# Cross-attention over 32 batches: the order of score and maximum matmuls, the first and last slots, and the layout in DRAM

## What was changed

In every step the score matmuls are issued ahead of the maximum matmuls. In the last batch the odd steps write their scores into `max_ps`, and its normalisation runs on VectorE. At the start one of the four fills of the stack's fourth row group is issued before slots -2 and -1, the others behind these; ScalarE makes the high parts of batch 0. In DRAM x, x transposed, ctx transposed and the result lie so that a partition reads or writes one run of 2 KB where it had two of 1 KB; the host arranges the arrays, and the weights likewise.

```diff
+        def scores_of(b, s):
+            return max_ps if isinstance(b, int) and b == B - 1 and s % 2 else score_ps
...
-                sp.dma_start(xc_raw[par][:, 0], x_t[b].rearrange("(k p) s -> p k s", p=P)).then_inc(xc_in[par], 16)
+                sp.dma_start(xc_raw[par][:, 0], x_t[b]).then_inc(xc_in[par], 16)
...
-            for r4 in range(RING):
+
+            def fill_fourth(r4, landed):
                 sp.dma_start(stack[r4][PLACE_ROWS - 1:P:PLACE_ROWS].rearrange("p l a m s -> p l a (m s)").bitcast(F32),
-                             fourth).then_inc(fourth_in, 16)
-            for n in range(FIRST_SLOT, LOOP_FROM):
+                             fourth).then_inc(landed, 16)
+
+            fill_fourth(0, fourth_first_in)
+            slot(FIRST_SLOT, FIRST_SLOT % RING)
+            slot(FIRST_SLOT + 1, (FIRST_SLOT + 1) % RING)
+            for r4 in range(1, RING):
+                fill_fourth(r4, fourth_in)
+            for n in range(FIRST_SLOT + 2, LOOP_FROM):
                 slot(n, n % RING)
...
-                wait(pe, exp_done, PAIRS * b + s)
+                dst = scores_of(b, s)
+                if isinstance(b, int) and b == B - 1 and s > 0:
+
+                    pe.wait_ge(max_done, PAIRS * B)
+                    pe.wait_ge(exp_done, PAIRS * b + s - 1)
+                else:
+                    wait(pe, exp_done, PAIRS * b + s)
...
                 for s in range(PAIRS):
+                    if live(n - 1):
+                        scores(n - 1, (r4 - 1) % RING, s)
                     if live(n):
                         maxima(n, r4, s)
-                    if live(n - 1):
-                        scores(n - 1, (r4 - 1) % RING, s)
...
             nc.scalar.preload_act_table_set("natural_log_exp_and_others")
+            for a in range(2):
+                act.wait_ge(xc_in[0] if a else x_first_in, 16)
+                nc.scalar.copy(xc_hi[0][:, a], xc_raw[0][:, a]).then_inc(xc_hi_done, 1)
...
+            def normalise_last():
+                b, bp = B - 1, (B - 1) % 2
+                dve.wait_ge(rstd_done, B)
+
+                dve.wait_ge(stored[bp], 8 * (b - bp))
+                for t in range(KT):
+                    nc.vector.tensor_scalar(normed[bp][:, t, :], z[bp][:, t, :], mean_var[bp][:, t, 0:1],
+                                            rstd[bp][:, t:t + 1], ALU.subtract, ALU.mult).then_inc(norm_done, 1)
+                dve.wait_ge(norm_done, KT * B)
+                nc.vector.tensor_tensor(normed[bp][:, :, :], normed[bp][:, :, :],
+                                        row_params[:, 1, :].unsqueeze(1).broadcast_to([P, KT, D]), ALU.mult).then_inc(gamma_done, 1)
+                dve.wait_ge(gamma_done, B)
+                nc.vector.tensor_tensor(normed[bp][:, :, :], normed[bp][:, :, :],
+                                        row_params[:, 2, :].unsqueeze(1).broadcast_to([P, KT, D]), ALU.add).then_inc(beta_done, 1)
...
+    def by_partition(a):
+        return a.reshape(a.shape[0], KT, P, a.shape[2]).transpose(0, 2, 1, 3)
```

More of the change, by code:

```diff
@@ L133, in xattn_kernel @@
         weights_split, consts_done, ones_set = sem("weights_split"), sem("consts_done"), sem("ones_set")
-        fourth_set, rows_cleared = sem("fourth_set"), [sem(f"rows_cleared{p}") for p in range(2)]
+        fourth_set, fourth_first_in = sem("fourth_set"), sem("fourth_first_in")
+        rows_cleared = [sem(f"rows_cleared{p}") for p in range(2)]
         bias_prod, bias_out_done = sem("bias_prod"), sem("bias_out_done")
@@ L164, in load_xc @@
                 wait(sp, xc_lo_done, 2 * (b - 1))
-                sp.dma_start(xc_raw[par][:, 0], x_t[b].rearrange("(k p) s -> p k s", p=P)).then_inc(xc_in[par], 16)
-                sp.dma_start(xc_raw[par][:, 1], c_t[b].rearrange("(k p) s -> p k s", p=P)).then_inc(xc_in[par], 16)
+                sp.dma_start(xc_raw[par][:, 0], x_t[b]).then_inc(xc_in[par], 16)
+                sp.dma_start(xc_raw[par][:, 1], c_t[b]).then_inc(xc_in[par], 16)
             def fill_stack(b, r4):
@@ L225, in slot @@
                     wait(sp, z_done, n - 3)
-                    sp.dma_start(x_in[r4 % 2][:, :, :], x[n - 2].rearrange("(t p) d -> p t d", p=P)
+                    sp.dma_start(x_in[r4 % 2][:, :, :], x[n - 2]
                                  ).then_inc(x_in_loaded[r4 % 2], 16)
@@ L229, in slot @@
                     sp.wait_ge(beta_done, n - 4)
-                    sp.dma_start(out[n - 5].rearrange("(t p) d -> p t d", p=P), normed[(r4 - 5) % 2][:, :, :]
+                    sp.dma_start(out[n - 5], normed[(r4 - 5) % 2][:, :, :]
                                  ).then_inc(stored[(r4 - 5) % 2], 16)
@@ L239, in slot @@
                     fill_stack(n + 2, (r4 + 2) % RING)
[L241 to L244, removed]
+            sp.dma_start(xc_raw[0][:, 0], x_t[0]).then_inc(x_first_in, 16)
+            sp.dma_start(w_raw[:, :, 0:2, :], w[:, :, 0:2, :]).then_inc(weights_in, 16)
+            sp.dma_start(xc_raw[0][:, 1], c_t[0]).then_inc(xc_in[0], 16)
             sp.dma_start(bias_qk[:, :], b_q_k).then_inc(consts_in, 16)
-            sp.dma_start(w_raw[:, :, 2:4, :], w_rows[:, :, 2:4, :]).then_inc(weights_rest_in, 16)
+            sp.dma_start(w_raw[:, :, 2:4, :], w[:, :, 2:4, :]).then_inc(weights_rest_in, 16)
             load_xc(1, 1)
@@ L363, in scores @@
                         rows = slice(HALF * side, HALF * (side + 1))
-                        mm = nc.tensor.matmul(score_ps[:, side, t, :], stack[r4][rows, pl, 1, m, t * P:(t + 1) * P],
+                        mm = nc.tensor.matmul(dst[:, side, t, :], stack[r4][rows, pl, 1, m, t * P:(t + 1) * P],
                                               stack[r4][rows, pl, 0, m, :], start=True, stop=True)
@@ L409, in _ @@
             slot(-1, RING - 1)
-            pe.wait_ge(fourth_in, 16 * RING)
+            pe.wait_ge(fourth_first_in, 16)
             slot(0, 0)
             bias_product()
+            pe.wait_ge(fourth_in, 16 * (RING - 1))
             for n in range(1, LOOP_FROM):
@@ L471, in exponentials @@
                 nc.scalar.activation(probs[:, p0:p0 + 2].rearrange("p h t s -> p (h t s)"),
-                                     score_ps[:, :, :, :].rearrange("p e t s -> p (e t s)"),
+                                     scores_of(b, s)[:, :, :, :].rearrange("p e t s -> p (e t s)"),
                                      ACT.Exp, scale=SCALE).then_inc(exp_done, 1)
@@ L607, in _ @@
             slots(dve, slot, output_bias)
+            dve.wait_ge(beta_done, B - 1)
+            normalise_last()
         @block.gpsimd
@@ L611, in split_xc @@
             def split_xc(b, bp, a):
-                if isinstance(b, int) and b == 0:
-                    pool.wait_ge(xc_in[0] if a else x_first_in, 16)
-                else:
+                if not (isinstance(b, int) and b == 0):
                     pool.wait_ge(xc_in[bp], 16 * (b - bp) + 32 - 16 * (1 - bp))
@@ L623, in split_xc @@
                     wait(pool, v_full, b - 1)
-                nc.gpsimd.tensor_tensor(xc_hi[bp][:, a], xc_raw[bp][:, a],
-                                        one_col[:, :].unsqueeze(2).broadcast_to([P, KT, S]),
-                                        ALU.mult).then_inc(xc_hi_done, 1)
+                if not (isinstance(b, int) and b == 0):
+                    nc.gpsimd.tensor_tensor(xc_hi[bp][:, a], xc_raw[bp][:, a],
+                                            one_col[:, :].unsqueeze(2).broadcast_to([P, KT, S]),
+                                            ALU.mult).then_inc(xc_hi_done, 1)
                 pool.wait_ge(xc_hi_done, 2 * b + a + 1)
@@ L662, in slot @@
             def slot(n, r4):
+                norm = live(n - 4) and not (isinstance(n, int) and n - 4 == B - 1)
                 later = live(n + 3) and not (isinstance(n, int) and n + 3 < 2)
@@ L668, in slot @@
                     scale_context(n - 3, (r4 - 3) % RING)
-                if live(n - 4):
+                if norm:
                     before_norm(n - 4, r4)
@@ L703 @@
     b_q_k = np.stack([b_qkv[a * D:(a + 1) * D][order][m * P:(m + 1) * P] for m in range(KT) for a in range(2)], axis=1)
+    def by_partition(a):
+        return a.reshape(a.shape[0], KT, P, a.shape[2]).transpose(0, 2, 1, 3)
     arrays = {
-        "x_t": x.transpose(0, 2, 1), "c_t": c.transpose(0, 2, 1), "x": x, "w": w, "b_q_k": b_q_k, "b_v": b_qkv[2 * D:][rows_of_context].reshape(KT, P).T,
+        "x_t": by_partition(x.transpose(0, 2, 1)), "c_t": by_partition(c.transpose(0, 2, 1)), "x": by_partition(x),
+        "w": w.reshape(KT, P, 4, D).transpose(1, 0, 2, 3), "b_q_k": b_q_k, "b_v": b_qkv[2 * D:][rows_of_context].reshape(KT, P).T,
         "rows": np.stack([np.asarray(L0_xattn_b_o), np.asarray(L0_xattn_ln_gamma), np.asarray(L0_xattn_ln_beta)]),
@@ L713 @@
     args.append(nc.dram_tensor("inverses", (2, GH, 2, KT * S), F32, kind="Internal").ap())
-    args.append(nc.dram_tensor("out", (B, S, D), F32, kind="ExternalOutput").ap())
```

(4 more changed lines are left out.)

## What the kernel has to compute

```python
Q = query @ Wq.T + bq; K = kv @ Wk.T + bk; V = kv @ Wv.T + bv   # each split in 16 heads
scores = einsum('bhqd,bhkd->bhqk', Q, K) / np.sqrt(16)
context = einsum('bhqk,bhkd->bhqd', softmax(scores), V)
y = context @ W_o.T + b_o + query
out = (y - mean(y)) / sqrt(var(y) + 1e-5) * ln_gamma + ln_beta
```

## The kernel as it stood

| What | Value |
|---|---|
| median time | 637.2 us |
| the profiled execution's own time; its span | 637.08 us; 635.3 us |
| busy: PE / DVE / ACT / POOL | 545.2 / 474.6 / 415.5 / 392.7 us |
| L506 DVE row_max, x256 | 312.9 us, mean 1222 ns |
| L471 ACT probs, x256 | 262.3 us, mean 1025 ns |
| L352 PE max_ps, x1024, idle before | 46.7 us, 35.1 of it until row_max L506 |
| L364 PE score_ps, x1024, idle before | 7.9 us, 4.0 of it until the DMA of neg_max |
| L646 POOL normed, x64 | mean 1240 ns |
| L541 DVE addition of 128x512, x32 | mean 692 ns |
| granted TensorE clock, 80 to 560 us | 1.00 |
| granted TensorE clock, 16 to 32 and 32 to 48 us | 0.83, 0.64 |

### Profiler output for the unedited kernel

One profiled execution on the slowest core, in us unless ns is written; L12 is line 12 of the kernel. 1 busy time (PEld: TensorE's weight loads), 2 busy tenths in 40 slices (PEclk: granted clock), 3 DMA queues, 4 the chain that ended last, 5 costly groups with the idle time before them and its releaser, 6 DMA issues.

```text
span 635.3 us, 16095 instructions
## 1 busy us (share of the span) xinstructions
PE 545.2 (86%) x5764; PEld 399.8 (63%) x5764; DVE 474.6 (75%) x683; ACT 415.5 (65%) x705; POOL 392.7 (62%) x327
## 2 busy tenths in 40 slices
PE   2478889999999999999999999999999999987731
PEld 3366666766766766666767667667667767644421
DVE  7156678888887888888888888888888887876431
ACT  1214677777777777777777777767777777765720
POOL 6233143676766767777666666667776766443577
PEclk9867899999999999999999999999999999988975
DMA  7934356666666666666655666566666655552230
GB/s 203 248 142 135 117 178 179 182 169 184 181 180 206 185 180 180 193 196 197 182 162 177 188 198 199 173 178 191 195 193 192 165 167 169 154 167 71 71 101 34
DMA packets 79088, 107.37 MB, mean 169 GB/s; under 512 B 15452, under 2 KB 49372, under 8 KB 78924
## 3 DMA queue, kind: packets, MB, share of 16 engines
q1 hardware_dynamic: 79052, 106.89, 57.4%
HBM read 35.06 MB, written 8.91 MB: 69 GB/s over the span
## 4 chain that ended last, share of the span: by engine, by line
PE 27%; SPq 26%; DVE 18%; DMA 13%; issue 8%; ACT 6%; POOL 1%; POOLq 0%; ACTq 0%; DVEq 0%
DVE row_max L506 13%; PE max_ps L352 8%; PE bank_c L279 8%; DMA inverses<-inv_sum 6%; SPq L173 5%; DMA stack<-neg_max 4%; SPq L184 4%; PE score_ps L364 4%; SPq L196 4%; ACT probs L471 3%; PE bank_b L279 3%; SPq L178 3%; SPq L190 2%; PE ctx_ps L338 2%; SPq L211 2%
## 5 line engine op out<-in xcount | busy, mean ns | idle before, releaser
L506 DVE TENSOR_REDUCE row_max<-max_ps 128x4 f32<-128x1024 f32 x256 | 312.9, 1222 | 79.0 <-PE max_ps L352 76.3
L471 ACT ACTIVATE probs<-score_ps 128x1024 f32<-128x1024 f32 x256 | 262.3, 1025 | 106.0 <-PE score_ps L364 105.4
L352 PE MATMUL max_ps<-stack 63*128 63x256 f32 x1024 | 132.4, 338 | 46.7 <-DVE row_max L506 35.1
L352 PEld LDWEIGHTS max_ps<-stack 63*128 63x128 f32 x1024 | 78.8, 190 | 126.2 <-DVE row_max L506 94.3
L338 PE MATMUL ctx_ps<-probs,v_ones 128*32 128x256 f32 x2048 | 139.7, 391 | 0.0
L634 POOL TENSOR_TENSOR x_in<-x_in,bias_out 128x512 f32<-128x512 f32 x32 | 41.2, 1287 | 149.4 <-ACT rstd L466 149.4
L364 PE MATMUL score_ps<-stack 64*128 64x256 f32 x1024 | 106.4, 286 | 7.9 <-DMA stack<-neg_max 4.0
L624 POOL TENSOR_TENSOR xc_hi<-xc_raw,one_col 128x512 fp32r<-128x512 f32 x62 | 65.2, 1052 | 59.2 <-DMA xc_raw<-in_c_t 38.4
L364 PEld LDWEIGHTS score_ps<-stack 64*128 64x128 f32 x1024 | 80.7, 190 | 13.5 <-DMA stack<-neg_max 7.5
L628 POOL TENSOR_TENSOR xc_lo<-xc_raw,xc_hi 128x512 fp32r<-128x512 f32 x62 | 80.2, 1293 | 4.9
L338 PEld LDWEIGHTS ctx_ps<-probs,v_ones 128*32 128x32 f32 x2048 | 53.9, 110 | 40.2 <-issue 1.4
(11 more groups left out here) (57 smaller groups left out, 933.6 us busy)
## 6 DMA issues: line engine op xcount, KB each, us to landing
stack<-qk_parts SPq DMA_DIRECT2D x96, 512.0 KB, 5.6
xc_raw<-in_x_t SPq DMA_DIRECT2D x32, 256.0 KB, 2.8
xc_raw<-in_c_t SPq DMA_DIRECT2D x32, 256.0 KB, 3.1
context<-ctx_t SPq DMA_DIRECT2D x128, 64.0 KB, 2.4
x_in<-in_x SPq DMA_DIRECT2D x32, 256.0 KB, 3.9
inv_rows<-inverses SPq DMA_DIRECT2D x64, 128.0 KB
out<-normed SPq DMA_DIRECT2D x32, 256.0 KB, 4.0
stack<-probs SPq DMA_DIRECT2D x4, 512.0 KB, 9.4
```

The costliest lines, as they stand in the source:

```text
L352: mm = nc.tensor.matmul(max_ps[:, side, t, :], stack[r4][rows, pl, 0, m, t * P:(t + 1) * P], stack[r4][rows, pl, 1, m, :], start=True, sto ...
L471: nc.scalar.activation(probs[:, p0:p0 + 2].rearrange("p h t s -> p (h t s)"), score_ps[:, :, :, :].rearrange("p e t s -> p (e t s)"), ACT. ...
L506: nc.vector.tensor_reduce(row_max[m][:, :, :, pl].rearrange("p t e -> p e t"), max_ps[:, :, :, :], AX.X, ALU.max).then_inc(max_done, 1)
```

## A guess before measuring

TensorE was taken to set the pace in the middle. From 637.2 us, 4 for the middle, 6 for the ramp, 4 for the last batch and 3 for the last normalisation gave 620 us, 8 times in 10 between 608 and 628.

## On the chip

The edit saved 2.8% of the run time.

The changed kernel takes 619.61 us, the median of four runs (617.36 to 620.42), beside 637.18 us before: a ratio of 0.9715 with a 95% interval of 0.9663 to 0.9767. Its profiled execution took 617.36 us, with a span of 615.5 us. Executions that ran disturbed, over 1.5% longer than the fastest of their kernel beside them, count in no ratio, clock range or spread here, and as the profiled one of the kernel with only the new end was such a one, only its last stretches are read. Each trace is one execution.

The account below looks back on a forecast made before the run.

Parts of the forecast that it names:

- the start: Ramp: with one fill ahead, the stack of batch 0 lands near 25 us instead of 31.6, saving 6 us.
- ScalarE's share in the splits of batch 0: Ramp: ScalarE's splits bring perhaps 0.5 us more, beside the 6 us of the earlier stack.
- The middle: Steady slots: scores first removes the step-1 wait, step 7 keeps its wait; net 0.1 to 0.15 us a slot, about 4 us.
- The prediction's two times for such a place: Step 2: ScalarE's exponential ends at 302.04, scores that come first would start at 302.01, so they wait.
- The last batch: Drain: two buffers leave the exponential's 1.03 us of about 1.62 us a pair; 0.55 us over seven pairs, 4 us.
- The last normalisation: Drain: 5.0 us on GpSimd becomes about 2.1 on VectorE, 3 us less.
- The layout: DRAM arrays: the longer runs were counted as nothing.
- The feared outcome: Middle: scores-first waits of 0.6 us a slot, 18 us, eat the ends' 13, giving 642 us; no separate chance given.

## Review

### Why the prediction was right, and which steps were not

The measured 619.6 us lies by the predicted 620, but two terms of the sum were wrong, and a gain that was not in it made up for them. Of the 19.8 us by which the profiled span fell, 7.5 lie before the first exponential, 7.2 in the two batches at the start and the three ahead of the last one, about 6 of these by TensorE's clock, 4.2 in the last batch and what follows it, and 1.0 in the middle.

**The main cause: the start.** Before, one queue issued four fills of the stack's fourth row group and the loads of batch 2 ahead of the first stack, so that this DMA was begun at 24.04 us though Q and K were ready at 18.33. With three of the fills put behind it (one fill and the loads of batch 2 still go ahead), it is begun at 17.00 us and TensorE's first maximum matmuls start at 24.73 in place of 31.77. ScalarE's share in the splits of batch 0 was to bring perhaps 0.5 us: Q and K are ready at 16.81, just before the queue is free at 16.96, but what ScalarE brought was not measured by itself. The prediction counted 6 us for the earlier stack and had it land near 25 us; it landed at 24.60, the first maxima start 7.0 us earlier and the first exponential 7.5. With the new start alone in the kernel before, the first maxima start 7.25 us earlier, and the ratio is 0.9797 (0.9732 to 0.9863), the lowest of any part of the change, which as a whole has 0.9715; in its trace 3.2 us are TensorE's clock at the end, below.

**The middle: the step that failed.** The prediction took the scores-first order to win 4 us in the steady slots: of the waits for VectorE's maxima at steps 1 and 7 the first would go, for much smaller waits on the exponential, and the second would stay. The wait for VectorE between 100 and 540 us fell from 18.3 us to nothing that the list of waits shows. But waits for ScalarE's exponential took 17.9 us, and those for the DMA of the maxima went from 4.0 to 5.0. By step, in these some 25 slots: 7.0 us at step 1 and 0.8 at step 3 are gone; at step 7 TensorE waits 11.1 us for the exponential in place of 10.5 for VectorE, so that wait stayed, as predicted, with another engine behind it (0.44 us each, for 0.39 by the prediction's times); and 4.8 us (26 times, 0.18 each) and 2.0 us (12 times, 0.17) are new behind the exponentials of steps 2 and 4. There ScalarE evicts a projection and then takes the exponential, and the next scores, now first in their step, wait for it. ScalarE in the kernel after, at such a step:

```profile
359.65 0.48 ACT L459 ACTIVATE qk_parts<-bank_b,bias_qk 128x256 fp32r<-128x256 f32 x1 [0.84 <-PE bank_b L289]
360.03 0.47 ACT L461 ACTIVATE qk_parts<-bank_b,bias_qk 128x256 fp32r<-128x256 f32 x1
360.38 1.02 ACT L488 ACTIVATE probs<-score_ps 128x1024 f32<-128x1024 f32 x1
```

TensorE's next scores in the same slot:

```profile
361.46 0.51 PE L380 MATMUL score_ps<-stack 64*128 64x256 f32 x4 [0.17 <-ACT probs L488]
```

The exponential ends at 361.40 and the scores start at 361.46, having waited 0.17 us. The prediction's two times for such a place, 302.04 and 302.01, put this wait at 0.03 us; that term was some six times too small, and 6.8 us at these two steps ate most of the 7.8 that steps 1 and 3 gave. Batches 2 to 27 took 452.0 us before and 451.1 after, 1.0 less for the 4 that were counted. With the order alone they took 455.3 us, and with everything but the order 449.5 us: between kernels the middle varies more than the order moves it.

**The last batch: a term mis-sized.** Two buffers for the last scores were to save 4 us, since the exponential's 1.03 us would be all that is left of a 1.62 us step. They saved 1.2 us, from 11.54 to 10.37 between the starts of the first and the last exponential, and the same 10.37 with the new end alone in the kernel before. The term left out ScalarE's other work between the exponentials, which the kernel after shows in its last batch:

```profile
580.85 1.02 ACT L488 ACTIVATE probs<-max_ps 128x1024 f32<-128x1024 f32 x1
582.82 1.02 ACT L488 ACTIVATE probs<-score_ps 128x1024 f32<-128x1024 f32 x1 [0.95 <-PE score_ps L380]
583.85 0.37 ACT L451 COPY ctx_t<-ctx_ps 128x256 f32<-128x256 f32 x1
584.12 0.30 ACT L480 ACTIVATE log_var<-mean_var,eps_col 128x2 f32<-128x2 f32 x1
584.45 0.20 ACT L483 ACTIVATE rstd<-log_var 128x2 f32<-128x2 f32 x1
584.56 1.00 ACT L488 ACTIVATE probs<-max_ps 128x1024 f32<-128x1024 f32 x1
585.46 0.61 ACT L474 CAST context_hi<-context 128x512 fp32r<-128x512 f32 x1
```

Four context copies, the deviation, a cast and the maxima's negation fill the steps, and one wait of 0.95 us for scores stays. Before the change ScalarE was busy for 9.70 of the 11.54 us, so only 1.84 us were idle, not 4; after it 9.23 of 10.37. The wait that stays is one that a second buffer can't remove: before those scores TensorE waits 1.5 us for the DMA of the second half's maxima.

**The last normalisation: right.** On VectorE it was put 3 us shorter; from the start of the deviation's second step to the end of the span it went from 8.1 us (627.23 to 635.3) to 5.0 (610.52 to 615.5).

**The layout: nearly nothing, as counted.** Longer runs in DRAM were counted as nothing; alone they have a ratio of 0.9954 (0.9917 to 0.9992), 0.5 to 5 us, and move the profiled span by 0.5 us. The 62,704 packets took 57.0% of the DMA engines' span, the 79,088 before 57.4%. The Trainium skill, page "DMA: Bandwidth & Descriptors", section "Specifications", puts the least transfer for line rate at 512 B, and pieces of 1 and of 2 KB are both longer; the trace agrees, as 16,384 pieces of 2 KB in place of 32,768 of 1 KB kept the engines busy as long.

**What was not foreseen: the clock at the ends.** Batches 0 and 1 lost 3.3 us and batches 28 to 30 lost 3.85, where the granted clock rose from between 0.81 and 0.90 to 1.00. The prediction's sum has no term for the clock. With the maxima still first, batches 29 and 30 took 34.74 us at 0.81 and 0.90 and, with the new start alone, 31.49 at 1.00: 3.2 us are the clock's, and 0.6 more the order's (30.86 after). In the same way batch 0 took 16.69 us at 0.99 in the kernel before with idle matmuls in TensorE's gaps and batch 1 16.51 at 1.00 with the new start alone, 33.2 together for 36.0 before and 32.7 after: about 2.8 us the clock's and 0.5 the order's. Those idle matmuls, four in each filled gap and with no wait taken away, brought batches 29 and 30 to 31.64 us. This gain of some 6 us stands against the 5.8 us that the middle and the last batch fell short (4 - 1.0 and 4 - 1.2): the right total is in part luck. The 6 us are those of one pair of traces, and the profiled execution of the kernel before had a mean granted clock of 0.951, as low as any of the 24 other runs that count (0.951 to 0.970), so in a usual pair of runs this gain is likely smaller.

What held the clock differs. At the start the order did: batches 0 and 1 took 32.7 and 32.8 us in the two traces with the scores first, and putting the maxima first again in the changed kernel brought them back to 35.8, at 0.87 and 0.90. At the end the clock held in that kernel too (31.5 us for batches 29 and 30), so there the order was not needed; whether it was the order or the shift in time that held it in the changed kernel stays open.

**The feared outcome.** New waits of 0.6 us a slot were to eat the gain. They came, 17.9 us for the exponential between 100 and 540 us, 0.7 a slot, but the 18.3 us for VectorE went: 22.9 us of waits in all for 22.3.

### What to carry to other kernels

When a wait on one engine is to be covered by moving work in front of it, look at what the moved work waits for, and add up everything the engine behind it does in that step, not only the operation of interest. On a single DMA queue the order of issue is a schedule: here bulk fills for later slots ahead of the first slot's data held it back by 7 us, and putting them behind cost nothing that the next slots show (with the maxima first, batches 0 and 1 took 35.84 us so, and 36.02 before). In ramp and drain, where engines idle by turns, read the granted clock by stretch before pricing anything by durations.

### What the runs showed of the hardware

At the end the same work kept the clock in some traces and lost it in others. In the kernel before, TensorE worked 1.05 us of 2.50 and the clock then fell to 0.50; with only the layout changed it worked 1.07 us and the clock fell too. With only the start changed, the same instructions in the same pattern, 1.07 us of 2.50, were followed by 1.00, and so were 1.05 us in the changed kernel with the maxima first again. Twelve runs of the kernel before had mean granted clocks from 0.951 (639.98 us) to 0.967 (633.53 us). The Trainium skill, page "TensorE: Matmul & The Clock Gate", section "Part 1: The HAM clock gate", says that activity releases the throttle and that the count of slow matmuls at a kernel's start differs from run to run of one kernel; the falls here are at the end, and these traces agree as far as the clock fell after a stretch of waiting, and not each time. Why it held in some of these kernels was not settled; a gain of this kind is no firm part of a kernel's time.

The way through the first slot follows the clock as well. From the first maxima to the first exponential it took 22.24 us at a granted clock of 0.58 (the new start alone), 20.66 at 0.67 (before) and 19.07 at 0.77 (the layout alone), with the same matmuls.
